# Four semaphores for the weights in the prologue of a two-layer graph network kernel, with TensorE's and VectorE's prologue work in another order

## The diff under test

The one semaphore becomes four: W_self and W_nb; W_comb; the two biases and b_comb; W, a_l and a_r. The load of W is issued behind b_comb. TensorE waits for the first pair of loads alone, transposes W_self and W_nb, then h of the first pair, then forms the products of the weights, then transposes h of the second pair, then handles the biases. ScalarE copies the transposed h of the first pair ahead of `ab`. VectorE takes the low part of h and of the first half of `ab`, then half of the attention columns, the second half of `ab`, `cbias`, the other half of the columns. TensorE's first product waits for both halves of `ab`, no longer for `cbias`.

```diff
@@ -190,7 +190,10 @@
         ps_hT = [ps_h, ps_w]
 
         waits_passed = sem("waits_passed")
-        weights_in = sem("weights_in")
+        wpair_in = sem("wpair_in")
+        wc_in = sem("wc_in")
+        bias_in = sem("bias_in")
+        watt_in = sem("watt_in")
         zeroed = sem("zeroed")
         consts = sem("consts")
         wT_ready = sem("wT_ready")
@@ -298,19 +301,19 @@
         def _(sp):
             sp.dma_start(xin[:, 0, :], x_v[0]).then_inc(x_in[0], 16)
             for i, w in enumerate((W_self, W_nb)):
-                sp.dma_start(w_in[i], w.rearrange("(c p) d -> p c d", p=P)).then_inc(weights_in, 16)
-            sp.dma_start(wc, W_comb.rearrange("(c p) d -> p c d", p=P)).then_inc(weights_in, 16)
+                sp.dma_start(w_in[i], w.rearrange("(c p) d -> p c d", p=P)).then_inc(wpair_in, 16)
+            sp.dma_start(wc, W_comb.rearrange("(c p) d -> p c d", p=P)).then_inc(wc_in, 16)
             sp.dma_start(xin[:, 1, :], x_v[1]).then_inc(x_in[1], 16)
             with nc.allow_non_contiguous_dma(reason="bias vectors as columns, 256 elements each"):
                 for i, b in enumerate((b_self, b_nb)):
                     sp.dma_start(bcol[:, 2 * i:2 * i + 2], b.rearrange("(c p) -> p c", p=P)
-                                 ).then_inc(weights_in, 16)
-            sp.dma_start(w_raw[:, :, 0:D], W.rearrange("(c p) d -> p c d", p=P)).then_inc(weights_in, 16)
+                                 ).then_inc(bias_in, 16)
             sp.dma_start(bcomb, b_comb.rearrange("(a d) -> a d", a=1).partition_broadcast(P)
-                         .rearrange("p a d -> p (a d)")).then_inc(weights_in, 16)
+                         .rearrange("p a d -> p (a d)")).then_inc(bias_in, 16)
+            sp.dma_start(w_raw[:, :, 0:D], W.rearrange("(c p) d -> p c d", p=P)).then_inc(watt_in, 16)
             for i, a in enumerate((a_l, a_r)):
                 sp.dma_start(abc[:, i, :], a.rearrange("(o h) d -> o (h d)", o=1).partition_broadcast(P)
-                             .rearrange("p a d -> p (a d)")).then_inc(weights_in, 16)
+                             .rearrange("p a d -> p (a d)")).then_inc(watt_in, 16)
 
             def adj_rows(k, e):
                 for f in range(2):
@@ -490,8 +493,16 @@
         @block.tensor
         def _(pe):
 
-            pe.wait_ge(weights_in, 16 * 9)
+            def transposes(k, b):
+                pe.wait_ge(h_ready, k + 1)
+                pe.wait_ge(hT_copied, k + 1)
+                for q in range(4):
+                    last = nc.tensor.transpose(ps_hT[b][:, q * P:(q + 1) * P],
+                                               h[:, b, q * P:(q + 1) * P], ident[:, :])
+                last.then_inc(hT_ready, 1)
+
             pe.wait_ge(consts, 4)
+            pe.wait_ge(wpair_in, 32)
             for i in range(2):
                 for c in range(2):
                     for q in range(2):
@@ -499,6 +510,8 @@
                                                    w_in[i][:, c, q * P:(q + 1) * P], ident[:, :])
                 last.then_inc(wT_ready, 1)
 
+            transposes(0, 0)
+            pe.wait_ge(wc_in, 16)
             for c in range(2):
                 for i in range(2):
                     if c == 0:
@@ -510,19 +523,12 @@
                                                 skip_group_check=True)
                 last.then_inc(wmm_ready, 1)
 
+            transposes(1, 1)
             pe.wait_ge(bwide_ready, 1)
             for q in range(4):
                 last = nc.tensor.matmul(ps_t32[0][:, 0:D], bwide[:, q, :], wc[:, q, :],
                                         start=(q == 0), stop=(q == 3))
             last.then_inc(wmm_ready, 1)
-
-            def transposes(k, b):
-                pe.wait_ge(h_ready, k + 1)
-                pe.wait_ge(hT_copied, k + 1)
-                for q in range(4):
-                    last = nc.tensor.transpose(ps_hT[b][:, q * P:(q + 1) * P],
-                                               h[:, b, q * P:(q + 1) * P], ident[:, :])
-                last.then_inc(hT_ready, 1)
 
             def products(k, b, e):
                 if e == 0:
@@ -537,9 +543,7 @@
                                                 stop=(c == 1 and hp == 1))
                 last.then_inc(mm_ready, 1)
 
-            transposes(0, 0)
-            transposes(1, 1)
-            pe.wait_ge(ab_ready, 3)
+            pe.wait_ge(ab_ready, 2)
             products(0, 0, 0)
             products(0, 0, 1)
             with pe.Fori(0, NP2 - 1) as i:
@@ -703,10 +707,10 @@
                                      ).then_inc(wT_copied, 1)
             stds(1)
             norm(1, 1)
+            high_hT(0, 0)
             for c in range(2):
                 act.wait_ge(wmm_ready, c + 1)
                 nc.scalar.activation(ab[0][:, c, :], ps_mm[c][:, :], ACT.Copy, scale=WSCALE).then_inc(ab_high, 1)
-            high_hT(0, 0)
             high_hT(1, 1)
             act.wait_ge(wa_step, 9)
             nc.scalar.activation(wext[:, 0, :, :], w_raw, ACT.Copy, scale=WSCALE).then_inc(ab_high, 1)
@@ -911,30 +915,38 @@
             factors(0)
             variances(1, 1, 0)
             factors(1)
-            dve.wait_ge(weights_in, 16 * 9)
+            dve.wait_ge(bias_in, 48)
             nc.vector.tensor_copy(bwide, bcol.unsqueeze(2).to_broadcast([P, 4, P])).then_inc(bwide_ready, 1)
 
-            n = 0
-            for c in range(2):
+            def attention_columns(c):
+
                 for i in range(2):
+                    n = 4 * c + 2 * i
+                    if n:
+                        dve.wait_ge(wa_step, n)
                     nc.vector.tensor_tensor(aprod, w_raw[:, c, 0:D], abc[:, i, :], ALU.mult).then_inc(wa_step, 1)
-                    n += 1
-                    dve.wait_ge(wa_step, n)
+                    dve.wait_ge(wa_step, n + 1)
                     nc.vector.tensor_reduce(w_raw[:, c, D + H * i:D + H * (i + 1)],
                                             aprod.rearrange("p (h d) -> p h d", h=H), AX_X, ALU.add
                                             ).then_inc(wa_step, 1)
-                    n += 1
-                    dve.wait_ge(wa_step, n)
-            nc.vector.tensor_scalar(w_raw[:, :, D + 2 * H:E1], w_raw[:, :, D + H:D + 2 * H], -1.0, None, ALU.mult
-                                    ).then_inc(wa_step, 1)
-
-            for c in range(2):
+
+            def ab_low(c):
+
                 dve.wait_ge(ab_high, c + 1)
                 nc.vector.scalar_tensor_tensor(ab[1][:, c, :], ps_mm[c][:, :], WSCALE, ab[0][:, c, :],
                                                ALU.mult, ALU.subtract).then_inc(ab_ready, 1)
+
+            low_hT(0, 0)
+            ab_low(0)
+            dve.wait_ge(watt_in, 48)
+            attention_columns(0)
+            ab_low(1)
             dve.wait_ge(wmm_ready, 3)
             nc.vector.tensor_tensor(cbias, ps_t32[0][:, 0:D], bcomb, ALU.add).then_inc(ab_ready, 1)
-            low_hT(0, 0)
+            attention_columns(1)
+            dve.wait_ge(wa_step, 8)
+            nc.vector.tensor_scalar(w_raw[:, :, D + 2 * H:E1], w_raw[:, :, D + H:D + 2 * H], -1.0, None, ALU.mult
+                                    ).then_inc(wa_step, 1)
             dve.wait_ge(ab_high, 3)
             nc.vector.scalar_tensor_tensor(wext[:, 1, :, :], w_raw, WSCALE, wext[:, 0, :, :],
                                            ALU.mult, ALU.subtract).then_inc(ab_ready, 1)
```

## The computation

```python
h = jnp.maximum(_layernorm(x, axis=-1), 0.0)
# layer 0
mask = (adj > 0).astype(x.dtype)
deg = jnp.sum(mask, axis=1, keepdims=True)
agg = mask @ h / jnp.maximum(deg, 1.0)
combined = jnp.concatenate([h @ W_self + b_self, agg @ W_nb + b_nb], axis=-1)
x = x + jax.nn.relu(combined @ W_comb + b_comb)
h = jnp.maximum(_layernorm(x, axis=-1), 0.0)
# layer 1
Wh = (h @ W).reshape(n, N_HEADS, D_K)
sl = jnp.einsum('nhd,hd->nh', Wh, a_l)
sr = jnp.einsum('nhd,hd->nh', Wh, a_r)
e = jax.nn.leaky_relu(sl[:, :, None] + sr.T[None, :, :], negative_slope=0.2)
alpha = softmax of e over the neighbours and the node itself
x = x + elu(einsum('nhm,mhd->nhd', alpha, Wh))
```

## Baseline

| | value |
|---|---|
| time before, median of 3 | 886.37 us |
| profiled execution, its time | 884.81 us |
| its span | 883.2 us |
| TensorE busy | 824.4 us, 93% |
| VectorE busy | 727.9 us, 82% |
| ScalarE busy | 688.8 us, 78% |
| TensorE's first instruction | 12.64 us |
| first products of h and ab | 22.46 us |
| loop over pairs, one pair in the chain of waits | 3.54 us |
| VectorE's first bits of adj, the second stage | 74.69 us |

### Profiler output for the unedited kernel

The page is one execution under the profiler, slowest core; times in us unless marked ns, Lnnn a source line. Parts: engine busy times, 40 slices in busy tenths (PEclk is TensorE's granted clock), DMA queues, the critical chain, the costliest instruction groups (busy, mean ns, idle before and its releaser), DMA issues.

```text
span 883.2 us, 26730 instructions
## 1 busy us (share of the span) xinstructions
PE 824.4 (93%) x10276; PEld 658.7 (75%) x10276; DVE 727.9 (82%) x1403; ACT 688.8 (78%) x966; POOL 154.4 (17%) x221
## 2 busy tenths in 40 slices
PE   3998899999999999869899999999999999999996
PEld 3444455555555555449899999999999999899996
DVE  3897587777778777587888999888999889998885
ACT  3676557676666666488999989899989999898993
POOL 0111355454546463300000000000000000000000
PEclk9999899999999999979999999999999999999999
DMA  7346768778787878640041011221101410111011
GB/s 220 119 142 218 276 244 299 294 288 306 286 303 280 308 278 304 102 105 26 0 95 48 0 48 48 46 49 48 48 0 47 95 48 0 47 47 48 0 24 36
DMA packets 74907, 115.33 MB, mean 131 GB/s; under 512 B 55584, under 2 KB 57504, under 8 KB 66688
## 3 DMA queue, kind: packets, MB, share of 16 engines
q1 hardware_dynamic: 67504, 94.19, 32.3%
q0 software_dynamic: 7376, 20.85, 7.7%
HBM read 98.17 MB, written 16.85 MB: 130 GB/s over the span
## 4 chain that ended last, share of the span: by engine, by line
PE 57%; DVE 19%; ACT 9%; issue 7%; DMA 5%; DVEq 1%; SPq 1%; ACTq 0%
PE ps_a L576 11%; PE ps_x L639 10%; PE ps_t L639 10%; PE ps_a L639 10%; PE ps_w L639 5%; PE ps_h L639 5%; DMA stage<-in_adj 5%; ACT stage L787 5%; DVE stage L1069 3%; DVE bits L961 3%; PE ps_x L534 1%; DVE stage L1059 1%; DVE mT L1080 1%; PE ps_t L562 1%; PE ps_a L534 1%
## 5 line engine op out<-in xcount | busy, mean ns | idle before, releaser
L576 PE MATMUL ps_a<-g,mT 128*128 128x512 f16 x1024 | 235.2, 384 | 2.5 <-DVE mT L972 2.5
L787 ACT ACTIVATE stage<-bits,sr 128x1024 int8<-128x1024 f32 x192 | 205.8, 1160 | 11.3 <-PE ps_w L639 10.9
L787 ACT ACTIVATE stage<-rows,sr 128x1024 int8<-128x1024 f32 x192 | 204.5, 1165 | 5.2 <-PE ps_w L639 5.1
L576 PEld LDWEIGHTS ps_a<-g,mT 128*128 128x128 fp8e4 x1024 | 101.1, 99 | 112.9 <-issue 7.8
L727 ACT ACTIVATE junk<-bits 128x2048 uint8<-128x2048 uint8 x64 | 122.3, 1910 | 68.1 <-DVE bits L961 63.3
L1069 DVE SCALAR_TENSOR_TENSOR stage<-stage,mask 128x1024 int32<-128x1024 int32 x128 | 156.1, 1219 | 19.2 <-ACT stage L787 19.0
L1080 DVE TENSOR_SCALAR mT<-stage 128x1024 int32<-128x1024 int32 x128 | 88.0, 687 | 29.1 <-PE ps_w L639 28.6
L639 PE MATMUL ps_x<-g,stage 128*128 128x130 f16 x1024 | 79.6, 220 | 14.8 <-DVE late L1121 10.6
L961 DVE TENSOR_SCALAR bits<-stage 128x2048 uint8<-128x2048 int32 x64 | 78.8, 1262 | 11.2 <-DMA stage<-in_adj 11.0
L639 PE MATMUL ps_t<-g,stage 128*128 128x130 f16 x1024 | 80.9, 220 | 0.1
L639 PE MATMUL ps_a<-g,stage 128*128 128x130 f16 x1024 | 80.6, 221 | 0.0
(11 more groups left out here) (144 smaller groups left out, 1284.5 us busy)
## 6 DMA issues: line engine op xcount, KB each, us to landing
stage<-in_adj SPq DMA_DIRECT2D x64, 1024.0 KB, 6.7
mask<-in_x SPq DMA_DIRECT2D x16, 256.0 KB, 2.7
own_scratch<-mask POOLq DMA_DIRECT2D x16, 256.0 KB, 3.0
rows<-in_x POOLq DMA_DIRECT2D x32, 128.0 KB, 3.1
rows<-own_scratch POOLq DMA_DIRECT2D x32, 128.0 KB, 5.4
x_scratch<-late POOLq DMA_DIRECT2D x32, 128.0 KB, 2.1
bits<-s_scratch SPq DMA_DIRECT2D x8, 512.0 KB, 4.6
rows<-s_scratch SPq DMA_DIRECT2D x8, 512.0 KB, 5.1
```

What stands on the lines that cost most here:

```text
L576: last = nc.tensor.matmul(ps_a[e][:, :], m[:, kk, b, :], g[:, 2 * kk + b, :], start=(kk == 0 and b == 0), stop=(kk == NK - 1 and b == 1))
L787: nc.scalar.activation(sign_bytes(sgn, k, b), srow[gr % 2], ACT.Sign, bias=sr[:, 2 * k + b, H + gr // NS:H + gr // NS + 1]).then_inc(act_s ...
```

## Expected

The prediction took ScalarE and VectorE to pace the prologue. The loop over pairs, needing VectorE free, would start 23.4 - 20.5 = 2.9 us earlier and keep its pace: 886.4 - 2.9 = 883.5 us, range 880.0 to 887.5.

## Measured

The edit hardly moved the run time (-0.47%).

| | before | after |
|---|---|---|
| median, 22 timed runs each | 888.93 us | 884.62 us |
| lowest to highest | 883.03 to 892.52 us | 875.81 to 890.94 us |
| profiled span | 883.2 us | 881.2 us |
| TensorE's first instruction | 12.64 us | 6.28 us |
| first products of h and ab | 22.46 us | 15.45 us |

The ratio of after to before is 0.9953, with an interval of 0.9933 to 0.9972: a gain of 4.3 us by the medians, 2.5 to 6.0 us by the interval. It is less than 1%, and still clear of the noise of this kernel.

The account below looks back on a forecast made before the run.

Parts of the forecast that it names:

- What bounds the prologue: Prologue: TensorE could begin at about 6.0 us, but not all 6.6 us are gained, since ScalarE and VectorE pace what follows.
- The size of the shift: Start of the loop over pairs: VectorE's last prologue subtraction ends at 20.5 instead of 23.4 us, so 2.9 us earlier.
- those of ScalarE: Prologue: normalises first pair until 8.24 us, then copies and second pair's deviation and normalisation, some 0.6 each; through near 14.0.
- The split of the columns as a source of the gain: VectorE's prologue: the split lets its work begin at about 12.7 us and fill the waits for ScalarE.
- The time itself: Whole kernel: 886.4 - 2.9 = 883.5 us, a gain of a third of a per cent.
- The shift arrives: From the loop to the end: 3.54 us a pair stays, nothing seen that would give the 2.9 us back.
- The clock as a way to lose: Stage bounded by TensorE: earlier work meets the clock gate again, costing about 6 us, giving 889.5; no chance of its own.

## Looking back

### Why the prediction was right, and what it sized or credited wrongly

**The main cause.** The change makes the kernel 4.3 us faster (medians of 22 runs, 2.5 to 6.0 by the interval) because TensorE no longer waits at 12.64 us for the last of nine weight loads, of which its first operation needs two, and starts at 6.28. ScalarE copies the transposed weights ahead of the deviation of the second pair of x, and VectorE, which stood idle for 5.61 us until that deviation came at 15.14 us, now has it at 9.48. So it finishes the prologue sooner and begins the loop over pairs at 19.10 instead of 23.45 us. With the new order kept and the waits for all loads put back, the loop began at 27.0 and the kernel took 892.4 us, 8.1 more than the kernel after beside it; with the early start alone and the old order on all engines the loop began at 19.9 and the kernel took 883.7 us in the mean of 23 runs, as long as the kernel after (884.1, 44 runs) within 1.8 us.

**What bounds the prologue: right for one trace of three, close in the others.** I had said that of TensorE's 6.6 us only a part is gained, because ScalarE and VectorE pace what follows, and that the products' earlier start (22.5 to 15.5 us) is not the gain. In the first trace of the kernel after, the chain of waits is that of x, ScalarE and VectorE. In the two others it runs through W_nb and TensorE up to 16.3 and 16.5 us, where VectorE needs the product of the biases; but VectorE waited there for 0.27 us at most, so the two chains are nearly equally long. With the early start alone VectorE waited for the load of a_r (13.3 us in all three traces) and the first products came at 19.3 us, yet the loop began within the scatter of that of the kernel after.

On the load's side, the one semaphore of the kernel before was waited for in full, and with nine loads on it the wait ended with a_r at 12.6 us, although W_nb had landed by 6.0. The Trainium skill, page "DMA: Bandwidth & Descriptors", section "Why a DMA increments its semaphore by 16 and not by 1", says that when two DMAs in flight share a semaphore, a wait for the count of the earlier one can pass before that one has fully landed, and it advises a semaphore for each buffer in flight. No run here waited for a part of the count.

**The size of the shift: 2.9 us forecast, 4.35 in the first trace of each kernel.** The mis-sized terms are those of ScalarE, by which VectorE's work begins. The forecast let ScalarE be through with the product's copies near 14.0, the low part of h begin at 12.7 and the first column at 14.1; measured are 13.4, 11.81 and 13.02. The operations it listed for ScalarE add up only to 12.6 (8.24, and two copies of 0.60, 0.29, 1.09, 0.57 and two of 0.60), and the wait for the second pair of x was not among its terms. That pair landed at 8.27 us instead of 8.68, which moves the deviation and normalisation ahead of all this. The end of the prologue comes out at 19.1 instead of 20.5. Two further traces of the kernel after, in which that pair landed at 8.80 and 9.19 us, have 20.1 and 20.3, close to the forecast, and one of before has 25.0. Over three traces each the means are 19.8 and 23.9, a shift of 4.1 us and 1.2 over the forecast: 0.7 because the prologue after is shorter than forecast, 0.5 because the first trace of before had an early landing of a_r (12.6 us, 13.9 in another).

**The split of the columns as a source of the gain: this step failed.** The prediction credited it with letting VectorE's work begin early and fill the waits for ScalarE. With the early start alone VectorE sat idle for 2.95 us until a_r landed, then ran gap-free, and was through at 19.9 all the same. Beside the early start the new order adds nothing that the timed runs show (883.7 us without it, 884.1 with it, known to 1.8 us); in the traces the first bits of adj come 0.7 us earlier with it, 72.0 against 72.7 in the mean of three each. Without the early start it costs: the loop began at 27.0 us, 3.5 us later than in the first trace of before, because column operations that could run at once now stand behind two waits for ScalarE.

**The time itself.** 883.5 us was forecast, from 886.4; measured are 884.6, from 888.9. The base rose by 2.6 us with more runs and the gain was larger by 1.4, and the two errors partly cancel: that the time lies so near is in part luck, and says less than the difference does.

**The shift arrives: right for the timed runs.** Copies of 13.7 us added ahead of the loop made the kernel 14.2 us slower, with an uncertainty of about 2.5 us, so later stages, their loads included, do not absorb a delay of this place. The smaller shifts agree: the first bits of adj stand 3.1 us earlier in the kernel after than before and 4.6 us later in the one with the new order alone (means of the traces), and the timed runs differ by 3.9 and 4.1 us the same ways. The profiled executions of before and after alone do not show it; that is below, under what stays open.

**The clock as a way to lose: right in kind, smaller than priced.** I named one more stretch at a lower clock and priced it at 6 us, about as long as it lasts. The row behind that has a granted clock of 0.72 over 6 us, which withholds 0.28 of 6 us, 1.7 us, and not 6. Such a stretch occurs in two of three traces of the kernel after, and costs 1.5 us: at 22 us the granted clock fell to 0.50, its level of 1.2 GHz, and six products took 2.74 us instead of 1.47. TensorE had stood still for 2.9 and 3.1 us before, waiting for VectorE's first low part of the loop; in the trace without the drop it was 2.8 us. Two of three traces of the early start alone have such a stretch too (one after a gap of 2.3 us), and so has the trace with the new order alone (after 3.15 us), but none of the three of before; with the 13.7 us of copies TensorE stood still for 16.5 us, and the same six products again took 2.74 us. The Trainium skill, page "TensorE: Matmul & The Clock Gate", section "Why this matters for your kernels", says that idle gaps between bursts of matmuls put the clock back to half rate; the traces agree in that every drop named here follows such a gap, though gaps of 2.8 us and, in the other trace of the early start alone, of 1.7 us were followed by none.

The timed runs point the same way. Run side by side, the runs of the kernel before average 887.7 us at a mean clock of 0.9798, those of after 884.3 at 0.9778. Time multiplied by clock, an estimate of the time at full clock for a kernel whose TensorE is busy 93% of the span, is 869.8 and 864.7: 5.1 us less, of which the lower clock gives back about 1.7. The early start alone, run beside them, had 882.0 us at 0.9808, which makes 865.0: its lead over the kernel after in these runs is one of the clock. That it is the stretch at 22 us that gives the 1.7 us back is argued, not shown, and so is the estimate itself.

**What stays open.** All three profiled spans of before (883.2, 880.3, 882.3 us) are as short as those of after (881.2, 883.4, 886.6), though the timed runs differ by 4 us. The place of most of it is known. When VectorE begins its operation on bits ahead of the last one, the kernel after still leads by 3.9 us in the mean of three traces each (351.0 against 354.9); when it begins the last one, by 0.5 (357.3 against 357.9). In between it waited 4.0 to 5.5 us for the last load of adj in all eight traces of the kernels with four semaphores (the kernel after, the early start alone, the new order alone, the one with the copies), and 3.0, none and 2.1 us in the three of before. It happened in kernels with a later prologue as well, so it is not the lead that causes it. The load shares its time with stores of x1 and Wh and a store of 4-byte pieces, which all kernels have. Why it should be slower was not found.

It may be that the three traces of before do not stand for its usual execution. Their executions took 884.8, 881.9 and 883.9 us, 3 to 6 under the mean of its timed runs (888.0), while the eight others lie 1.3 us over the medians of theirs on average. Whether a usual execution of before waits for that load as long as the others do, no trace shows.

### What to carry to other kernels

Give each group of loads that has its own first user a semaphore of its own, and price it by the engine that the next stage waits for, not by the one that starts sooner: 6.4 us for TensorE were 4 for the kernel. Test the wait and the reordering that comes with it apart: here the first alone gave all of the gain within 1.8 us, and the second alone a loss of 4 us (0.3 to 6.0 by its interval). And for a difference of half a per cent, run the kernel before against itself: four runs of it once gave a ratio of 0.9947 with an interval clear of 1.

### What the runs showed of the hardware that I had not expected

Runs of one program differ mostly by the clock. The kernel before took 882.0 us at a mean granted clock of 0.984 and 891.5 us at 0.976 in two runs of one set; multiplied by the clock these are 867.9 and 870.1. It is not all: the four runs and the seven runs of this kernel that differed by a ratio of 0.9947 had mean clocks of 0.9805 and 0.9776, and their products, 867.3 and 870.2, still differ by 2.9 us, half of the 5.7 between the times. So a saving of 4 us can hide behind a clock that is 0.005 lower, and clocks belong beside times.

The same load lands at different times in different executions: a_r between 12.6 and 13.9 us over the traces of before, W_nb between 6.0 and 7.1 over those with the early start. A prologue read from a single trace carries about 1 us of this.
